# Two tiles per weight block in the opening of a gated-linear-attention layer, and an earlier load of the output weights

## The edit

- Opening: tile 1 gets its own decay buffers in the memory of S, which is not in use yet (`FK`, `FQ`), and tile 0 its own K and Q in the memory of SM and SB (`KT0`, `QT0`). The weight blocks come in the order V, K, Q, G, and TensorE uses each for both tiles. Both tiles' decays are made beside the V blocks.
- V's first block comes in four parts and its second in two, each with a semaphore.
- Tile 0's masked scores, state, and outputs are made among the eight gate blocks. The first copy of the state moves from ScalarE to VectorE, and tile 0's norm factor from ScalarE's Ln and Exp to VectorE and GpSimd's power. XT of tile 2 waits for the sixth gate block.
- In the loop, VectorE copies the second V half before it gates the second half output.
- Passage to the second phase: the stores of the second half of tile 14 (`store_half(NT - 2, 2)` and `3`) stand behind the loads of WO and of the first OT; WK2 waits for the first OT and WV2 for the second.
- The loads of Wo's pieces begin when the last gate block, and not the last Q block, has landed.

```diff
--- before.py
+++ after.py
...
+
+        KT0, QT0 = SM, SB
+        FK = [F1, S[:, 0:2048], F1]
+        FQ = [F2, S[:, 2048:4096], F2]
+
+        def decays(F, j):
+            return F[j] if j < 2 else F[2]
...
             if j == 0:
                 names = ["gk", "Z0", "Z1"]
             elif j == 1:
-                names = ["gk", "Z0", "Z1", "kt0", "kt1", "st0", "st1", "st2", "st3", "A0", "A1", "o0", "o1", "o2", "o3"]
+                names = ["gk", "Z0", "Z1", "kt0", "kt1", "A0", "A1", "st0", "o0", "st1", "o1", "st2", "o2", "st3", "o3"]
...
+        GORDER = [(0, 0), (1, 0), (0, 1), (1, 1), (0, 2), (0, 3), (1, 2), (1, 3)]
...
-                E.wait_ge(s_qe, 2 * s + hp + 1)
-                E.wait_ge(s_ke, 2 * s + hp + 1)
+                kt, qt = (KT0, QT0) if s == 0 else (KT, QT)
+                E.wait_ge(s_qe, 2 * s + hp + 1 if s > 1 else 1 + 2 * hp if s == 0 else 2 + 2 * hp)
+                E.wait_ge(s_ke, 2 * s + hp + 1 if s > 1 else 1 + 2 * hp if s == 0 else 2 + 2 * hp)
...
             def q_unit(j, half):
-                key_major(PX[half], WQ, s_wq, XT[j % 2], half, j == 0).then_inc(s_qp, 1)
+                key_major(PX[half if j > 1 else j], WQ, s_wq, XT[j % 2], half, j == 0).then_inc(s_qp, 1)
 
             def k_unit(j, half):
-                key_major(PX[half], WK, s_wk, XT[j % 2], half, j == 0).then_inc(s_kp, 1)
-
-
-            def v_block(t, b):
+                key_major(PX[half if j > 1 else j], WK, s_wk, XT[j % 2], half, j == 0).then_inc(s_kp, 1)
+
+
+            def v_block(t, b, kcs=range(8)):
                 if b > 0:
                     E.wait_ge((s_vd, s_va)[t], b)
-                block_major(PX[t], WV, XT[t], b).then_inc(s_vp, 1)
-
-            def g_block(t, b):
-                block_major(PX[t], WG, XT[t], b).then_inc(s_gp, 1)
+                return block_major(PX[t], WV, XT[t], b, kcs)
+
+            def g_block(n):
+                t, b = GORDER[n]
+                if t == 0:
+                    E.wait_ge(s_wg[b], 16)
+                if n < 2:
+                    E.wait_ge(s_qe, 3 + n)
+                else:
+                    E.wait_ge(s_sg, n - 1)
+                block_major(PX[n % 2], WG, XT[t], b).then_inc(s_gp, 1)
 
             E.wait_ge(s_xt[0], 16)
-            E.wait_ge(s_wv[0], 16)
-            v_block(0, 0)
+            for part in range(4):
+                E.wait_ge(s_wva[part], 16)
+                mm = v_block(0, 0, (2 * part, 2 * part + 1))
+            mm.then_inc(s_vp, 1)
             E.wait_ge(s_xt[1], 16)
-            v_block(1, 0)
+            v_block(1, 0).then_inc(s_vp, 1)
             E.wait_ge(s_gw, 32)
             E.wait_ge(s_init, 2)
             low_rank(0)
-            E.wait_ge(s_wv[1], 16)
-            v_block(0, 1)
+            E.wait_ge(s_wvb[0], 16)
+            v_block(0, 1, range(4))
             E.wait_ge(s_z1b, 1)
             gate_logits(py(0, "Z0"), 0)
             gate_logits(py(0, "Z1"), 1)
...
+            E.wait_ge(s_wvb[1], 16)
+            v_block(0, 1, range(4, 8)).then_inc(s_vp, 1)
+            v_block(1, 1).then_inc(s_vp, 1)
             E.wait_ge(s_ez, 1)
             low_rank(1)
+            E.wait_ge(s_wv[2], 16)
+            v_block(0, 2).then_inc(s_vp, 1)
             E.wait_ge(s_z1b, 2)
             E.wait_ge(s_ez, 2)
             gate_logits(py(1, "Z0"), 0)
             gate_logits(py(1, "Z1"), 1)
+            v_block(1, 2).then_inc(s_vp, 1)
+            E.wait_ge(s_wv[3], 16)
+            v_block(0, 3).then_inc(s_vp, 1)
+            v_block(1, 3).then_inc(s_vp, 1)
+            E.wait_ge(s_vd, 4)
+            k_unit(0, 0)
+            E.wait_ge(s_va, 4)
+            k_unit(1, 0)
             E.wait_ge(s_cst, 32)
             E.wait_ge(s_ez, 3)
             key_transposes(0)
+            E.wait_ge(s_ke, 1)
+            k_unit(0, 1)
+            E.wait_ge(s_ke, 2)
+            k_unit(1, 1)
             E.wait_ge(s_ez, 4)
             key_transposes(1)
-            E.wait_ge(s_ke, 1)
             q_unit(0, 0)
+            E.wait_ge(s_ke, 4)
+            q_unit(1, 0)
+            E.wait_ge(s_ktc, 1)
+            scores(1, 0, 0)
+            E.wait_ge(s_qe, 1)
+            q_unit(0, 1)
+            E.wait_ge(s_qe, 2)
+            q_unit(1, 1)
+            E.wait_ge(s_ktc, 2)
+            scores(1, 0, 1)
+            g_block(0)
+            E.wait_ge(s_pm, 1)
             first_state(0)
-            E.wait_ge(s_ktc, 2)
+            g_block(1)
+            E.wait_ge(s_pm, 2)
+            chunk_out(1, 0, 0)
+            E.wait_ge(s_su, 2)
+            E.wait_ge(s_sb, 1)
             first_state(1)
-            E.wait_ge(s_ke, 2)
-            q_unit(0, 1)
-            E.wait_ge(s_su, 2)
+            g_block(2)
+            E.wait_ge(s_og, 2)
+            chunk_out(1, 0, 1)
+            E.wait_ge(s_su, 4)
+            E.wait_ge(s_sb, 2)
             first_state(2)
-            E.wait_ge(s_su, 4)
+            g_block(3)
+            g_block(4)
+            E.wait_ge(s_og, 4)
+            chunk_out(1, 0, 2)
+            E.wait_ge(s_su, 6)
+            E.wait_ge(s_sb, 3)
             first_state(3)
-            E.wait_ge(s_qe, 1)
-            k_unit(1, 0)
-            E.wait_ge(s_su, 6)
-            scores(1, 0, 0)
-            E.wait_ge(s_su, 8)
-            scores(1, 0, 1)
-            E.wait_ge(s_qe, 2)
-            k_unit(1, 1)
-            chunk_out(1, 0, 0)
-            E.wait_ge(s_pm, 2)
-            chunk_out(1, 0, 1)
-            E.wait_ge(s_ke, 3)
-            q_unit(1, 0)
-            E.wait_ge(s_og, 2)
-            chunk_out(1, 0, 2)
-            E.wait_ge(s_og, 4)
+            g_block(5)
+            E.wait_ge(s_og, 6)
             chunk_out(1, 0, 3)
-            E.wait_ge(s_ke, 4)
-            q_unit(1, 1)
+            g_block(6)
+            g_block(7)
...
             for j in range(2, NT):
                 s = j - 1
+                E.wait_ge(s_su, 8 * s)
                 if j == 2:
-                    E.wait_ge(s_og, 6)
-                else:
-                    E.wait_ge(s_su, 8 * s)
+                    E.wait_ge(s_sb, 4)
...
                 scores(j, s, 0)
                 if j == 2:
-                    E.wait_ge(s_qe, 3)
+                    E.wait_ge(s_sg, 7)
...
                 E.wait_ge(s_z1b, j + 1)
                 if j == 2:
-                    E.wait_ge(s_qe, 4)
+                    E.wait_ge(s_sg, 8)
                 else:
                     E.wait_ge(s_ke, 2 * j)
...
-            def gate_block(t, b):
-                E.wait_ge(s_gp, 2 * b + t + 1)
+            def gate_block(n):
+                t, b = GORDER[n]
+                E.wait_ge(s_gp, n + 1)
                 E.activation(SG[t][:, :].rearrange("p (a c) -> p a c", a=2)[:, :, b * 512:(b + 1) * 512],
-                             PX[t][:, :].rearrange("p (a c) -> p a c", a=2), AF.Silu).then_inc(s_sg, 1)
+                             PX[n % 2][:, :].rearrange("p (a c) -> p a c", a=2), AF.Silu).then_inc(s_sg, 1)
...
             def first_state(h):
                 E.wait_ge(s_st, h + 1)
                     ins = E.activation(SB[:, c * 512:(c + 1) * 512], ps[:, kc2 * 512:(kc2 + 1) * 512], AF.Identity,
                                        scale=EAC[0][:, c:c + 1])
                 ins.then_inc(s_sb, 1)
-                E.copy(S[:, h * 1024:(h + 1) * 1024], ps[:, :]).then_inc(s_su, 2)
...
             v_block_copy(1)
+            low_rank_copy(1)
+            logits_exp(1, py(1, "Z0"), 0)
+            logits_exp(1, py(1, "Z1"), 1)
             v_block_copy(2)
+            logits_ln(1)
             decay_q(0)
             decay_k(0)
             v_block_copy(3)
-            for b in range(4):
-                gate_block(0, b)
-                gate_block(1, b)
-            low_rank_copy(1)
-            logits_exp(1, py(1, "Z0"), 0)
-            logits_exp(1, py(1, "Z1"), 1)
+            decay_q(1)
+            decay_k(1)
             k_copy(0)
             k_copy(1)
-            logits_ln(1)
-            for h in range(4):
-                first_state(h)
-            decay_q(1)
-            decay_k(1)
-            for h in range(4):
-                norm(1, 0, h)
+            gate_block(0)
+            first_state(0)
+            gate_block(1)
+            squares(1, 0, 0)
+            first_state(1)
+            gate_block(2)
+            squares(1, 0, 1)
+            first_state(2)
+            gate_block(3)
+            gate_block(4)
+            squares(1, 0, 2)
+            first_state(3)
+            gate_block(5)
+            squares(1, 0, 3)
+            gate_block(6)
+            gate_block(7)
...
+                if s == 0:
+                    E.wait_ge(s_sg, (1, 3, 5, 6)[h])
...
+            def first_rms(h):
+                E.wait_ge(s_sq, 2 * h + 2)
+                E.tensor_scalar(rln[:, 2 * h:2 * h + 2], ssq[:, 2 * h:2 * h + 2], 1.0 / 512.0, EPS,
+                                ALU.mult, ALU.add).then_inc(s_rl, 1)
+
+            def first_state(h):
+                E.wait_ge(s_sb, h + 1)
```

(145 more changed lines are left out.)

21 lines of the change are left out of this document (removed).

## The program it belongs to

```python
# x: (8, 4096, 1024) f32; 4 heads, key size 256, value size 512 a head
q = heads(x @ Wq) * 256 ** -0.5;  k = heads(x @ Wk);  v = heads(x @ Wv)
gk = heads(log_sigmoid(x @ gk_w1 @ gk_w2 + gk_b2) / 16)
for t in range(4096):                                   # a scan over tokens
    S = S * exp(gk[t])[..., None] + k[t][..., None] * v[t][..., None, :]
    o[t] = einsum('bhk,bhkv->bhv', q[t], S)
o = o * rsqrt(mean(o * o) + 1e-5) * g_norm_w * silu(x @ Wg)
x = layernorm(x + o.reshape(B, L, 2048) @ Wo)

x_prev = x shifted by one token (zero first)            # the second layer
xr = mu_r * x + (1 - mu_r) * x_prev;  xk = mu_k * x + (1 - mu_k) * x_prev
out = layernorm(x + sigmoid(xr @ W_r) * (square(relu(xk @ W_k)) @ W_v))
```

## Where the time went without the edit

| | us |
|---|---|
| time, median of 3 runs | 1477.42 (1477.17 to 1477.68) |
| the profiled execution, its own time | 1477.66 |
| span of the profile, the slowest core (core 3) | 1476.1 |
| spans of the eight cores | 1469.1 to 1476.1 |
| TensorE busy (its share of the span) | 1398.1 (95%) |
| VectorE busy | 814.0 (55%) |
| ScalarE busy | 623.7 (42%) |
| GpSimd busy | 100.6 (7%) |
| DMA of the chain that ended last | 4% |

### One profiled run, no edit

One profiled execution on the slowest core, in us unless ns is written; L12 is line 12 of the kernel. 1 busy time (PEld: TensorE's weight loads), 2 busy tenths in 40 slices (PEclk: granted clock), 3 DMA queues, 4 the chain that ended last, 5 costly groups with the idle time before them and its releaser, 6 DMA issues.

```text
span 1476.1 us, 22711 instructions; the slowest of 8 cores (1469.1 to 1476.1 us)
## 1 busy us (share of the span) xinstructions
PE 1398.1 (95%) x8312; PEld 791.2 (54%) x8312; DVE 814.0 (55%) x1369; ACT 623.7 (42%) x922; POOL 100.6 (7%) x105
## 2 busy tenths in 40 slices
PE   4999999999999999999999937999999999999995
PEld 2465655654664665565466533555555555555553
DVE  1136665576666666657666622555555555555553
ACT  1455364455446436444534602333333333333332
POOL 2001000001000100000000000000000000000000
PEclk9999999999999999999999978999999999999998
DMA  9964153306212541230231178643445555444111
GB/s 137 167 125 98 45 100 72 72 30 111 75 37 58 93 85 38 72 73 29 59 74 37 39 208 233 144 101 100 101 106 109 105 123 104 127 126 104 44 43 58
DMA packets 160863, 135.11 MB, mean 92 GB/s; under 512 B 132657, under 2 KB 134961, under 8 KB 158642
## 3 DMA queue, kind: packets, MB, share of 16 engines
q1 hardware_dynamic: 151538, 86.01, 24.0%
q0 software_dynamic: 9216, 47.65, 16.4%
HBM read 91.11 MB, written 44.04 MB: 92 GB/s over the span
## 4 chain that ended last, share of the span: by engine, by line
PE 90%; DMA 4%; DVE 2%; ACT 1%; issue 1%; POOL 0%; SPq 0%; DVEq 0%; ACTq 0%; POOLq 0%
PE PX L183 24%; PE PX L205 15%; PE PY L490 13%; PE PY L532 8%; PE PX L557 7%; PE PX L549 7%; PE PX L193 3%; PE PY L301 3%; PE PY L264 3%; DMA OT<-o_scr 2%; DMA WV<-wv 2%; PE PY L266 2%; PE PX L490 2%; DVE F L818 1%; PE PX L320 1%
## 5 line engine op out<-in xcount | busy, mean ns | idle before, releaser
L183 PE MATMUL PX<-WG,XT 128*128 128x512 bf16 x896 | 202.5, 379 | 2.3 <-DVE V L782 2.2
L183 PE MATMUL PX<-WV,XT 128*128 128x512 bf16 x896 | 200.2, 379 | 0.0
L490 PE MATMUL PY<-WO,OT 128*128 128x512 bf16 x896 | 195.7, 379 | 0.0
L183 PEld LDWEIGHTS PX<-WG,XT 128*128 128x128 bf16 x896 | 86.7, 98 | 110.2 <-issue 7.8
L490 PEld LDWEIGHTS PY<-WO,OT 128*128 128x128 bf16 x896 | 87.7, 98 | 102.7
L183 PEld LDWEIGHTS PX<-WV,XT 128*128 128x128 bf16 x896 | 87.1, 98 | 99.4
L723 ACT ACTIVATE SJ<-U 128x1024 bf16<-128x1024 f32 x32 | 33.8, 1057 | 235.7 <-DVE U L939 235.7
L812 DVE SCALAR_TENSOR_TENSOR SG<-PY,rms,SG 128x512 bf16<-128x512 f32 x112 | 78.5, 743 | 81.3 <-ACT rms L616 81.3
L205 PE MATMUL PX<-XT,WQ 128*128 128x256 bf16 x1024 | 118.6, 275 | 0.0
L837 DVE SCALAR_TENSOR_TENSOR S<-S,EAC,PY 128x512 f32<-128x512 f32 x112 | 78.6, 744 | 72.3 <-PE PY L301 72.3
L610 ACT ACTIVATE SQJ<-PY 128x512 bf16<-128x512 f32 x128 | 75.2, 594 | 96.2 <-PE PY L266 93.3
(11 more groups left out here) (113 smaller groups left out, 1696.6 us busy)
## 6 DMA issues: line engine op xcount, KB each, us to landing
o_scr<-SG SPq DMA_DIRECT2D x64, 256.0 KB, 2.0
XB<-x SPq DMA_DIRECT2D x16, 1024.0 KB, 6.6
out<-W POOLq DMA_DIRECT2D x15, 1024.0 KB, 8.3
XT<-xt POOLq DMA_DIRECT2D x16, 512.0 KB, 7.0
WS<-wo SPq DMA_DIRECT2D x16, 512.0 KB, 6.4
WV<-wv POOLq DMA_DIRECT2D x4, 1024.0 KB, 28.0
WG<-wg POOLq DMA_DIRECT2D x4, 1024.0 KB, 51.4
wo_scr<-WSB SPq DMA_DIRECT2D x16, 256.0 KB, 2.2
```

Source lines behind the costliest of these rows:

```text
L183: mm = E.matmul(ps[:, ng * 512:(ng + 1) * 512], xt[:, kc * 256 + tb * 128:kc * 256 + tb * 128 + 128], w[:, blk * 4096 + kc * 512:blk * 409 ...
L490: mm = E.matmul(ps[:, ng * 512:(ng + 1) * 512], OT[i % 2][:, kc * 256 + tb * 128:kc * 256 + tb * 128 + 128], WO[:, kc * 1024 + ng * 512:kc ...
```

## Measured

The kernel now needs 1.7% less time.

The changed kernel takes 1452.85 us, against 1477.55 us for the kernel before in the same comparison: ratio 0.983, interval 0.9808 to 0.9852, which is 24.7 us less. The forecast was 1443 us, 34 us less, with a range of 1436 to 1453. One in four executions of each kernel was slow, with some cores at a lower granted clock (1590.01 and 1502.84 us; the other three have medians of 1451.82 and 1477.42 us), and in the profile of the new opening by itself two cores were so and are left out of its medians.

What follows compares the result with a forecast made beforehand. The prediction took the kernel to be bound by TensorE, with the change acting where it stands idle or waits for loads. Sum: 1477.4 - 28 (passage) - 5 (opening) - 1 (loop) = 1443 us, between 1436 and 1453.

Steps and rivals of the forecast that it cites:

- 28 us from the passage: Passage to the second phase: 30.9 us and 1.4 us taken off, 4 us given back, net 28 us.
- Removing the wait for OT, 30.9 us: Passage: WO issued near 830 and OT near 844.5, both landed when the last scores end at 863.7; 30.9 us off.
- the 1.4 us that the first output projection was to get back: Passage: the first projection ran 8.51 us instead of 7.07 after the idle time; 1.4 us more off the path.
- 4 us given back to later loads: Passage: second OT, WR2 and XB wanted 30 us earlier, sharing the queues with WK2 and WV2; 4 us allowed as loss.
- 5 us from the opening: Opening: gains from V's blocks in parts and from K, Q and state waits and clock, less new waits; net 5 us.
- 1.6 and 1.8 us for V's blocks in parts: Opening: V's first block mostly done when its last part lands at 17.9; removes 1.6 us wait, about 1.8 us work.
- 3.4 and 0.8 us of waits: Opening: TensorE's waits in the K, Q and state stage, 3.4 and 0.8 us, counted as gain.
- 1.7 us of clock: Opening: the K, Q and state stage's clock of 0.93 costs 1.7 us, counted as gain.
- 3 us of new waits: Opening: new waits for squares, GpSimd's power, gated, next output and tile 2's late XT, estimated to cost 3 us.
- 1 us from the loop's swapped copy: Loop: the swapped V copy gives about 1 us, the projections staying as they are.
- The other side: Passage and opening: OT loads still take 34.6 us, landing at 879 and 914; opening's chain costs 8 us; 1478 us.

## Afterwards

### Why the time came out 24.7 us lower, and not 34

The main cause of the gain is the passage to the second phase. Before, SyncE's queue stood until 855.8 us at stores that wait for gated outputs. Only then could the output weights WO (4 MB) be loaded, and with them, at 859.5 us, the transposed output OT of the first tile, while two more weights of 2 MB each, WK2 and WV2, were loaded too; TensorE waited 30.9 us for OT. With two stores moved behind the loads of WO and OT, WO was issued at 829.2 and OT at 843.3, and the projection started right behind the last scores, at 861.8. On the kernel before, the moved stores and the waits that keep WK2 and WV2 behind the two OT loads, and nothing else, gave a ratio of 0.9843, 23.3 us less; the new opening and the loop's swapped copy by themselves gave 0.997, 4.4 us less, and with them TensorE still waited 28.9 us for OT. The forecast was a gain of 28 us from the passage, 5 from the opening and 1 from the loop; the time came out at the slow end of its range, 0.15 us inside it.

- **Removing the wait for OT, 30.9 us: right**, on every core. So was the 1.4 us that the first output projection was to get back: it ran 7.07 us, where it had run 8.51 us behind the wait.
- **4 us given back to later loads: the term that was mis-sized most.** The forecast saw that the second OT, the weights WR2 and the layer's input XB would be wanted 30 us earlier and would share the queues with WK2 and WV2, but put no rows under the number. The second OT was in time. The second XB and the transposing load of YT, the normalised output, were not. VectorE makes XR, which the R projection reads, from YT, and has work on the second XB ahead of it in its program: TensorE's wait for XR rose from 2.5 to 9.5 us in the median of the cores (10.7 on the slowest), and behind that wait the R projection took 9.0 us in the median instead of the 7.07 of five cores before (8.7 on the other three). That is 9 us given back.
- **What makes that wait long is WV2's load.** It is issued from GpSimd's queue when the second OT has landed, at 877.6, and shares the DMA engines with WR2, XB and YT just as these become urgent; from 877 to 897 us they are busy nearly throughout. With WV2 alone held back until YT had landed, the wait for XR fell to 3.5 us and the kernel took 1446.9 us, ratio 0.978; the R projection still took 8.75 us in the median, so nearly 2 us of the 9 are not explained by WV2. With XB moved ahead in its queue instead, VectorE waited for YT in XB's place, the wait for XR stayed at 8.6 us and the time at 1452.5 us, ratio 0.981: XB's late place in the queue, which the chain of waits names, is by itself worth 0.9 us of that wait.
- **5 us from the opening: too much; tile 2, the first of the loop, starts 1.7 us earlier** (120.2 against 121.9 us, median). The forecast's own terms, 1.6 and 1.8 us for V's blocks in parts, 3.4 and 0.8 us of waits and 1.7 us of clock, less 3 us of new waits, add up to 6.3 and not 5. The old waits did go, but one term gave nothing and two new costs came. V's first block in parts is worth nothing: with it loaded whole again tile 2 starts at 119.6 us. In parts TensorE starts earlier, but then waits for the second tile's XT or for the next block; on the slowest core its first twelve matmuls, after 11.2 us of standing idle, took 0.425 us each, twice the 0.216 us of full clock, that is 1.2 GHz (granted clock 0.78 over the stretch). VectorE's last V copy stands behind 4.8 us of scans, so the first projection of the keys waits 2.25 us and then takes 8.8 us instead of 7.15 on six of the eight cores; with copy and scans exchanged the wait is gone and tile 2 starts at 117.0 us. And the gated outputs cost 2.3 us in two waits, within the 3 us that the forecast allowed for the new chain; it had no term for the wait for the V copy and the slow projection behind it.
- **1 us from the loop's swapped copy: about 2, as far as the stages tell.** The waits of TensorE for V in the loop (three, of 2.2 us in all, on the slowest core) are gone, and the loop takes 738.1 us instead of 740.4 in the median. The swap was not run by itself; the five other kernels with it have 737.3 to 738.7, the kernel before with the passage's edits alone, without it, 739.6. Against it stands a new wait for KS, a transposing load of the keys that is now issued 11.7 us later, behind the first outputs' stores: 2.8 us on the slowest core, 0.9 in the median. The forecast had no term for it.
- **The other side**, that both OT loads still take 34.6 us from issue to landing and the gain is eaten, did not come: with WO mostly landed the first OT took 9.5 us from issue to landing and the second 16.7.

The spans of the cores fell by 26.9 us in the median, and the slowest by 23.8. The wait for XR is near 8 us on four cores and near 11 on the other four. On the first four the second OT load takes the queue 12.6 to 13.2 us and YT's 7.7 to 8.4, on the others 14.4 to 15.2 and 10.1 to 11.1; why their transfers are slower stays open.

### What to carry to other kernels

A load that blocks the critical engine can be freed by moving what stands ahead of it in the queue, and then the next 30 us of the queue have to be costed anew: list every load that shares the DMA engines there, with the time at which it is first read, and hold back the ones that are read last, from whichever queue they come. A chain of waits names the last of several late loads; that it names one does not say that moving this one helps. When a producer's order is changed on an in-order engine, look for a short copy that frees a buffer and now stands behind long work.

### What the runs showed of the hardware

- Two transposing loads of YT took the issuing queue 2.7 us on quiet DMA engines (the kernel before, at 920 us), 4.5 us beside WR2 and XB on the slowest core of the kernel with WV2 held back (2.7 on four of its cores), and 10.6 us with WV2 as well, on the slowest core of the changed kernel. The loads of OT took it 5.9 us beside the end of WO's load, 14.7 us beside WK2 and XB, and 32.5 us beside WO, WK2 and WV2, 8 MB. A queue that issues such a load is closed to everything behind it for that time: OT's load of 860.3 us held it to 875.0, and WR2 and XB were issued at 875.1 and 875.7.
- Starting TensorE earlier on loads that trickle in can give nothing. On the slowest core of the changed kernel the first twelve matmuls, after 11.2 us of standing idle, took 0.425 us each, and the sixteen behind a wait of 2.2 us took 0.41 us each again, where on five other cores they took 0.226. The Trainium skill, "TensorE: Matmul & The Clock Gate", section "What's actually happening", says that TensorE works at 1.2 GHz when it has been idle; the trace agrees with 0.425 us for 512 columns where the warm matmuls follow each other in 0.216 us.
